# Second and third round of the shared expert's up products moved in the order of steps

## The edit

Round 1 (H.1) leaves the attention and comes behind R.ln1 of the expert list, so behind the last output projection (C.out0, C.out1). Round 2 (H.2) leaves its place in front of the output projection and comes behind X.2, with only R.gates, which has no work for TensorE, between it and round 3 (H.3). Round 2 takes bank 5 where it had bank 0. Round 2 now waits for `c_sc` of the last sequence, which reads bank 5, and round 3 for the end of round 2 (`h_h`). The first up product of the expert groups (bank 0) waits for rounds 0 and 1 and no longer for round 2. The work is the same.

```diff
         LAST = """R.ln1 C.qv R.ln2 R.tr R.logit R.route R.pos C.q S.rest H.0 C.qt R.slot C.s0 C.s1 R.copy T.send C.p0
-                  C.s2 H.1 C.p1 C.s3 C.p2 C.p3 C.den C.spread H.2 C.out0 C.out1 C.square""".split()
-        EXPERTS = """R.ln1 R.ln2 X.begin X.0 R.tr R.logit X.1 R.route R.pos X.2 R.gates H.3""".split() + \
+                  C.s2 C.p1 C.s3 C.p2 C.p3 C.den C.spread C.out0 C.out1 C.square""".split()
+        EXPERTS = """R.ln1 H.1 R.ln2 X.begin X.0 R.tr R.logit X.1 R.route R.pos X.2 H.2 R.gates H.3""".split() + \
             [f"X.{n}" for n in range(LAG, GROUPS + LAG + 1)]
 
         def shared_bank(rnd):
 
-            return bank[(0, 1, 0, 5)[rnd]]
+            return bank[(0, 1, 5, 5)[rnd]]
 
@@ h_pe
                 at(pe, "c_x3", 2 * r + 1, 2, 2)
                 if r == 2:
-                    at(pe, "h_h", 0, 1, 1)
+                    at(pe, "c_sc", DENSE, 1, 1)
                 elif r == 3:
-                    at(pe, "c_sc", DENSE, 1, 1)
+                    at(pe, "h_h", 2, 1, 1)
@@ g_up
                 if j == 0:
                     pe.wait_ge(s_wex, 16)
-                    at(pe, "h_h", 2, 1, 1)
+                    at(pe, "h_h", 1, 1, 1)
```

## What the kernel has to compute

```python
x_flat = x.reshape(-1, C)                      # 2048 tokens x 256
su = x_flat @ w_shared_up                      # 256 -> 2 x 64
y_s, g_s = jnp.split(su, 2, axis=-1)
shared = jax.nn.silu(g_s) * y_s @ w_shared_down
scores = jax.nn.sigmoid(x_flat @ w_gate)
_, topk_idx = jax.lax.top_k(scores, TOPK)      # 6 of 64 experts
...
x_disp = jnp.zeros((E, CAP, C), x.dtype).at[flat_e, pos].set(x_flat[token_ids], mode='drop')
up = jnp.einsum('ecd,edh->ech', x_disp, w_up)
g_r, v_r = jnp.split(up, 2, axis=-1)
h_r = jax.nn.silu(g_r) * v_r
out_r = jnp.einsum('ech,ehd->ecd', h_r, w_down)
...
return (shared + routed).reshape(B, T, C)
```

## Baseline

| | before |
|---|---|
| median of 3 runs | 666.33 us (664.48 to 668.22) |
| the profiled execution's own time | 671.15 us |
| its span | 668.8 us |
| TensorE busy | 560.5 us (84%) |
| VectorE busy | 428.0 us (64%) |
| GpSimd busy | 304.8 us (46%) |
| ScalarE busy | 250.8 us (37%) |
| chain that ended last, by engine | PE 57%, DVE 14%, POOL 8%, issue 8%, ACT 8%, DMA 3% |

### One profiled run, no edit

How to read it: one execution, slowest core, us unless ns; L and a number is a source line. 1 busy time by engine, 2 the same in 40 slices (tenths; PEclk the granted TensorE clock), 3 DMA queues, 4 the chain that set the end, 5 groups by cost and what they waited for, 6 DMA issues and landing times.

```text
span 668.8 us, 11043 instructions
## 1 busy us (share of the span) xinstructions
PE 560.5 (84%) x3658; PEld 411.2 (61%) x3658; DVE 428.0 (64%) x1362; ACT 250.8 (37%) x498; POOL 304.8 (46%) x364
## 2 busy tenths in 40 slices
PE   5646978899999998999998999786675699996794
PEld 3435766667767857856856865744324477875462
DVE  3767554837876887886886886545724555554165
ACT  2503403525524533543543543351343455552000
POOL 1152003104204833843852752755862456776464
PEclk9856988999999999999999999899677999999588
DMA  8999960000000110110010010012805556523972
GB/s 338 374 274 311 387 232 1 0 1 1 1 2 0 55 49 0 42 59 0 34 67 0 25 65 1 26 42 100 348 19 174 160 174 192 162 98 109 417 271 69
DMA packets 45143, 78.30 MB, mean 117 GB/s; under 512 B 3941, under 2 KB 35467, under 8 KB 44592
## 3 DMA queue, kind: packets, MB, share of 16 engines
q1 hardware_dynamic: 34848, 55.56, 25.2%
q0 software_dynamic: 7104, 16.98, 7.3%
q10 hardware_dynamic: 3152, 5.26, 2.2%
HBM read 37.09 MB, written 43.98 MB: 121 GB/s over the span
## 4 chain that ended last, share of the span: by engine, by line
PE 57%; DVE 14%; POOL 8%; issue 8%; ACT 8%; DMA 3%; DVEq 0%; POOLq 0%; ACTq 0%
PE ps L766 9%; PE ps L694 8%; PE ps L777 5%; PE ps L1033 4%; ACT store_c L521 4%; PE ps L970 4%; PE ps L823 3%; PE ps L835 3%; PE ps L930 3%; PE ps L946 3%; PE ps L717 2%; POOL xdisp L1623 2%; PE ps L739 2%; PE ps L793 2%; POOL xtok L1552 2%
## 5 line engine op out<-in xcount | busy, mean ns | idle before, releaser
L1623 POOL DMA_INDIRECT xdisp<-send,slots x84 | 86.6, 1031 | 27.3 <-issue 27.3
L521 ACT ACTIVATE store_c<-ps 128x1024 f32<-128x1024 f32 x64 | 62.0, 1021 | 62.0 <-PE ps L823 62.0
L1634 POOL DMA_INDIRECT routed<-mix_gy,mix_where x64 | 62.8, 981 | 39.1 <-issue 26.2
L777 PE MATMUL ps<-w_sb,hT 128*128 128x256 f32 x256 | 62.2, 393 | 2.2 <-DVE hT L1199 2.2
L766 PE MATMUL ps<-x1hi,w13hi 128*128 128x256 f32 x256 | 60.9, 320 | 2.3 <-DVE hT L1199 2.2
L694 PE MATMUL ps<-xT,win 128*128 128x256 f32 (+1 forms) x192 | 54.0, 430 | 8.7 <-DMA win<-in_w_in 3.1
L777 PEld LDWEIGHTS ps<-w_sb,hT 128*128 128x128 f32 x256 | 48.0, 194 | 16.0 <-issue 7.2
L1584 POOL TENSOR_TENSOR rs<-rs,mhalf 128x20 f32<-128x20 f32 x16 | 56.7, 3555 | 0.6
L1559 POOL TENSOR_TENSOR rstdA<-mvA,ln_eps 128x2 f32<-128x2 f32 x8 | 1.6, 195 | 114.6 <-DVE mvA L1107 114.6
L766 PE MATMUL ps<-x1lo,w13hi 128*128 128x256 f32 x256 | 52.4, 287 | 0.0
L766 PE MATMUL ps<-x1hi,w13lo 128*128 128x256 f32 x256 | 52.1, 286 | 0.0
(11 more groups left out here) (238 smaller groups left out, 1225.3 us busy)
## 6 DMA issues: line engine op xcount, KB each, us to landing
routed<-send SPq DMA_DIRECT2D x1, 12288.0 KB, 81.4
mix_wex<-routed SPq DMA_DIRECT2D x7, 1536.0 KB, 10.6
xdisp<-send SPq DMA_DIRECT2D x1, 8832.0 KB, 48.8
mix_gx<-xdisp SPq DMA_DIRECT2D x16, 552.0 KB
mix_wex<-in_wexp SPq DMA_DIRECT2D x1, 6144.0 KB, 20.2
xtok<-in_x SPq DMA_DIRECT2D x1, 2048.0 KB, 18.0
w13raw<-in_w SPq DMA_DIRECT2D x2, 1024.0 KB, 20.6
out<-mix_lnE ACTq DMA_DIRECT2D x8, 256.0 KB, 3.3
```

The source lines that it names most:

```text
L521: nc.scalar.activation(prob[n % 2][:, 2 * p:2 * p + 2, :], ps[:, 3 + 2 * p:5 + 2 * p, :], ACT.Exp)\
L777: last = mm(halves(bank[1])[:, t, :], hT[:, h, t * P:(t + 1) * P], w2_sb[:, h, :], start=h == 0, stop=h == HT - 1)
L1623: Gp.indirect_dma_start(out=xdisp, out_offset=bass.IndirectOffsetOnAxis(ap=to[:, t, k:k + 1], axis=0), in_=row[:, t, :], in_offset=None, b ...
L1634: Gp.indirect_dma_start(out=routed, out_offset=bass.IndirectOffsetOnAxis(ap=where[:, j, i:i + 1], axis=0), in_=gy[:, j % YBUF, i, :], in_o ...
```

## Timing with the edit

New time over old: 1.0106, so slower.

| | before | changed |
|---|---|---|
| first timing, median | 666.86 us (4 runs) | 673.71 us (671.45 to 674.46, 4 runs) |
| ratio, first timing | | 1.0106 (95% interval 1.0072 to 1.0141) |
| second timing, median | 666.89 us (23 runs) | 671.23 us (667.96 to 674.83, 12 runs) |
| ratio, second timing | | 1.0074 (1.0041 to 1.0106) |
| profiled execution's own time | 671.15 us | 671.45 us |

The changed kernel is slower by about 5 us by the longer timing (0.74% of 666.9) and 7 us by the shorter one; the intervals overlap between 1.0072 and 1.0106. The two profiled executions are of almost equal span, because that of before (671.15 us) was one of the longer ones of its kernel, whose 23 runs of the second timing spread from 661.27 to 671.29 us, and that of the changed kernel (671.45 us) the shortest of its four. So spans say nothing here; stretches do.

The account below looks back on a forecast made before the run. The prediction took the last dispatched rows to bound the experts' start, and saturated TensorE what follows the second passage. It summed 666.3 + 4.8 = 671.1 us and predicted 671.2 us, range 668.3 to 675.5 us.

Parts of the forecast that it names:

- main term: Between the third expert group and the first dense product: two rounds in a row instead of one, 4.8 us more.
- idle gap: TensorE's wait before the first expert transpose, 4.72 us before the change; claimed to grow as the attention ends some 5 us earlier.
- The experts' start does not move: End of dispatch: GpSimd's scatters wait for neither moved round, so the first expert group still starts near 509.4 us.
- The attention ends 5 us earlier and the idle gap grows: Before the experts: 3.78 and 1.88 us of TensorE leave the attention; round 1 runs inside the gap; worth nothing at the end.
- the rival: Round 1 in the gap before the experts keeps the clock up: about 4 us come back, 667 us; held unlikely.
- A second passage of 4.8 us: Behind X.2, round 3 waits through bank 5 for VectorE to finish round 2, the first dense product for round 3: 4.8 us more.
- Nothing takes the delay up again: Behind the second passage TensorE is busy throughout and the closing sums' loads wait for its last dense product; the 4.8 us stay.
- Some tenths to some us on top from the clock: If the granted clock falls in the added idle time, a few tenths to some us may come on top of 671.1 us.

## Looking back

### Why the prediction was right in its main term and wrong on the idle gap

The main cause of the measured loss: the change puts round 2 of the shared expert directly in front of round 3, and the first dense product can't start before round 3 is done. One round and its readers (TensorE's matmuls, two reads by ScalarE, two operations of VectorE, nothing overlapping; a passage) take 4.8 us, TensorE has nothing else in its order meanwhile, and what follows is bound by TensorE (busy 20.00 of 20.00 us from 560 to 580 us). In the changed kernel timed a second time, the two rounds took 4.78 and 4.84 us, the way from the first expert transpose to the first dense product was 4.88 us longer than before, and the kernel 4.9 us slower (ratio 1.0074, 1.0041 to 1.0106). With rounds 1 and 2 both put in front of the experts, where TensorE waits for the dispatched rows anyway, the kernel took 667.61 us beside 667.79 us of before. With round 2 alone moved behind the third expert group it took 670.86 us beside the same 667.79 us. That 4.88 and 4.9 us agree so closely is in part luck: in the same traces the stretch from the first dense product to the issue of the loads for the closing sums was 1.6 us longer than before and the rest of the execution 6 us shorter, and with both rounds in front of the experts the way from the first expert transpose to the first dense product was 2.1 us longer than before while the kernel was not slower.

- **The experts' start does not move.** Predicted because GpSimd's scatters set it and they wait for neither moved round. From round 0 to the first expert transpose it was 35.50 us before and 35.03 us after, and 35.05 to 35.93 us in the six other traces, with or without round 1 in the attention. Right.
- **The attention ends 5 us earlier and the idle gap grows.** The size was wrong, which did no harm to the time. From round 0 to the end of the output projection it was 30.8 us before (502.83 + 1.89 - 473.94) and 27.8 us after (495.39 + 2.91 - 470.53): 3.0 us less. They came with round 1: from round 0 to the last transposes ahead of the projection it was 26.6 us before (500.50 - 473.94) and 23.4 us after (493.93 - 470.53). Taking out round 2 gave nothing: from those transposes to the end of the projection it was 4.2 us with round 2's 1.88 us between them (502.83 + 1.89 - 500.50) and 4.4 us without (495.39 + 2.91 - 493.93), as TensorE now waited 0.69 us for ScalarE's `yT` and the projection ran partly at half clock (2.91 us against 1.89 us). Round 1, placed behind the projection, then filled the difference with 2.70 us, so that the idle time before the first expert rows was 4.77 us against 4.72 us. The gap did not grow. Neither did the rival come true by which round 1 in the gap keeps the clock up: the first expert transposes took 1.11 us as before, and the 32 matmuls that the prediction named 1.93 us against 1.94 us. The 4 us that it priced this rival at are also more than its row holds: 10 us at a granted clock of 0.69 lose at most 3.1 us.
- **A second passage of 4.8 us.** Right: 4.78 and 4.84 us measured in one trace, 4.78 us and, partly at half clock, 5.75 us in the other, and 6.01 us each with matmuls added that made it longer, which the time followed (676.71 us). The wait named, that of the shared bank, is the one that TensorE stands in, but two others end shortly behind it. With a bank of its own for round 2 the two rounds took 8.83 us together against 9.62 us: 0.8 us. ScalarE then began to read round 3 2.8 us after it was done with round 2: 1.5 us until VectorE had finished with the buffers that both rounds use, and 1.3 us for the step that makes the expert gates of the last sequence, which stands between the rounds in the order of VectorE and ScalarE. The Trainium skill, PSUM — Partial Sum Buffer, "Summary: rules for kernel authors", advises a different bank where PSUM is read while matmuls run; by that rule TensorE went straight on to round 3, and the trace agrees (no idle time between them), but the waiting moved behind round 3, 5.23 us.
- **Nothing takes the delay up again.** Right for the work: behind the first dense product TensorE idled only 0.30 and 0.82 us, at the end of the expert groups and in both kernels alike. From that product to the issue of the loads for the closing sums it was 84.2 us before and 85.8 to 86.7 us after; most of the 1.6 to 2.5 us more are half clock at its start (the first dense product took 3.22 and 3.75 us against 1.97 us). But in the profiled executions the closing stretch, from that issue to the end, was 53.0 us before and 47 us after. The difference is granted clock, told below, and with it the two spans came out equal although the medians differ by 4 to 7 us. Whether the change has a part in that difference or it is only between executions, the single traces don't show.
- **Some tenths to some us on top from the clock.** This was open and stays so. The first timing gave 7.1 us (4.8 to 9.4), the second 4.9 us (2.7 to 7.1). With the waits filled by idle matmuls that kept the clock up the kernel took 669.84 us, with 671.23 us for the changed kernel beside it and overlapping intervals. If there is a clock term beyond 4.8 us, it is of the order of 2 us; not shown. The sum was 671.1 us, with nothing worked out for the clock. The predicted 671.2 us and the second timing's 671.23 us agree, which by the spread of either kernel's runs is partly luck; the first, 673.71 us, lies 2.5 us higher and within the range.

### What to carry to other kernels

Work moved out of a stretch that has slack gains nothing; what it costs at the new place depends on whether the engine has other work between it and what waits for it. A small step with readers on two other engines costs its full round trip, not its matmul time (1.9 us of matmuls, 4.8 us of passage), when it lands next to another of its kind: put it where the engine waits anyway, or where that engine has other work behind it that doesn't wait for it. Giving it a PSUM bank of its own is not enough while its readers share buffers or stand behind another step (0.8 us of 4.8 us here). And when two profiled executions have the same span, compare stretches between the same events before saying where time went.

### What the runs showed of the hardware

The closing sums start at half clock in every trace, behind 7.5 to 7.9 us in which TensorE idles for their loads. How long they stay there differed between executions: the block of six matmuls took 2.93 us at half and 1.56 us at full clock, and the kernel before had four such blocks at half clock (granted clock 0.52 from 620 to 640 us),

```profile
623.21 2.93 PE L1033 MATMUL ps<-mix_wex,ident_sb 128*128 128x256 f32 x6
...
635.22 2.93 PE L1033 MATMUL ps<-mix_wex,ident_sb 128*128 128x256 f32 x6
...
639.22 1.56 PE L1033 MATMUL ps<-mix_wex,ident_sb 128*128 128x256 f32 x6
```

the changed kernel one (0.74 from 620 to 640 us):

```profile
629.50 2.93 PE L1033 MATMUL ps<-mix_wex,ident_sb 128*128 128x256 f32 x6
...
633.21 1.56 PE L1033 MATMUL ps<-mix_wex,ident_sb 128*128 128x256 f32 x6
```

With three idle matmuls in each wait it was two blocks, with five four. Over the eight traces the five in which the first dense product ran at less than full clock (2.75 to 3.75 us) had a closing stretch of 46.9 to 47.9 us, and the three in which it ran at full clock (1.89 to 2.00 us) one of 49.3 to 53.0 us. That is a correlation in single executions, with no cause shown. The Trainium skill, TensorE: Matmul & The Clock Gate, section "What's actually happening", states that how many matmuls run at the lower clock at the start of a kernel varies between runs of the same kernel. The two traces of the changed kernel show the like in mid-kernel (the 32 matmuls of the third expert group took 1.94 us in one and 1.08 us in the other). Such shifts of 2 to 6 us are as large as the effect sought here, and the times of the kernel before spread from 661.27 to 671.29 us over 23 runs.
